# A third table buffer, weights in quarters, and three changes of order in an attention and expert kernel

**Profile.** How to read it: one execution, slowest core, us unless ns; L and a number is a source line. 1 busy time by engine, 2 the same in 40 slices (tenths; PEclk the granted TensorE clock), 3 DMA queues, 4 the chain that set the end, 5 groups by cost and what they waited for, 6 DMA issues and landing times.

```text
span 206.1 us, 4968 instructions; the slowest of 8 cores (201.1 to 206.1 us)
## 1 busy us (share of the span) xinstructions
PE 186.2 (90%) x1802; PEld 114.5 (56%) x1802; DVE 175.6 (85%) x373; ACT 129.9 (63%) x239; POOL 134.6 (65%) x154
## 2 busy tenths in 40 slices
PE   5777989998999968999999999999789999999993
PEld 5554546444544433544444434445358888888883
DVE  6986799999996949499799999999996668787885
ACT  2136478996996972798898998998874123223220
POOL 8654009999999896299899999999805281800000
PEclk9999999999999995799999999999999999999999
DMA  4406936386699997429836443510000000000001
GB/s 127 148 19 149 331 70 180 138 231 155 140 213 191 201 236 222 172 52 255 235 92 196 168 113 146 186 35 0 3 0 3 0 3 0 0 0 2 3 0 51
DMA packets 8258, 23.00 MB, mean 112 GB/s; under 512 B 1066, under 2 KB 2650, under 8 KB 8234
## 3 DMA queue, kind: packets, MB, share of 16 engines
q1 hardware_dynamic: 7946, 21.74, 37.8%
q10 hardware_dynamic: 288, 0.95, 1.8%
HBM read 21.29 MB, written 1.39 MB: 110 GB/s over the span
## 4 chain that ended last, share of the span: by engine, by line
PE 47%; ACT 13%; DMA 11%; DVE 10%; issue 10%; POOL 6%; ACTq 0%; SPq 0%; DVEq 0%; POOLq 0%
DMA tables<-bias_rows 8%; ACT prob L566 8%; PE ps L967 7%; PE ps L947 7%; PE ps L1092 6%; POOL prob L442 5%; DVE ps L694 4%; PE ps L929 4%; PE ps L1079 4%; PE ps L1081 3%; PE ps L1080 3%; DMA xq<-x_queries 3%; PE ps L886 3%; DVE prob L720 2%; ACT tables L536 2%
## 5 line engine op out<-in xcount | busy, mean ns | idle before, releaser
L442 POOL TENSOR_TENSOR prob<-prob,tables 128x512 f32<-128x512 f32 x68 | 99.5, 1491 | 10.4 <-ACT prob L566 10.1
L694 DVE CUSTOM_DVE_ANT_0 ps<-ps,tables 128x1024 f32<-128x1024 f32 x64 | 77.5, 1234 | 12.1 <-DMA tables<-bias_rows 6.3
L566 ACT ACTIVATE prob<-ps 128x512 f32<-128x512 f32 x128 | 73.0, 599 | 15.6 <-PE ps L952 9.1
L947 PE MATMUL ps<-qst,kst 98*128 98x512 bf16 x128 | 49.0, 389 | 4.7 <-ACT prob L566 2.1
L720 DVE TENSOR_TENSOR prob<-prob,tables 128x512 f32<-128x512 f32 x53 | 43.9, 838 | 0.0
L929 PE MATMUL ps<-kst,qst 72*128 72x512 bf16 x128 | 38.9, 387 | 2.6 <-DVE row_max L694 2.6
L967 PE MATMUL ps<-prob,vall 128*32 128x128 f32 x1024 | 35.6, 280 | 0.1
L967 PEld LDWEIGHTS ps<-prob,vall 128*32 128x32 f32 x1024 | 26.5, 111 | 12.7 <-issue 6.5
L947 PEld LDWEIGHTS ps<-qst,kst 98*128 98x128 bf16 x128 | 12.2, 97 | 33.5 <-ACT prob L566 20.8
L536 ACT ACTIVATE tables<-tables 128x704 f32<-128x704 f32 x32 | 25.0, 783 | 1.4 <-DMA tables<-bias_rows 0.8
L590 ACT ACTIVATE prob<-ps 128x512 f32<-128x512 f32 x16 | 9.6, 598 | 25.7 <-PE ps L1081 24.0
(11 more groups left out here) (135 smaller groups left out, 195.5 us busy)
## 6 DMA issues: line engine op xcount, KB each, us to landing
tables<-bias_rows SPq DMA_DIRECT2D x15, 704.0 KB, 6.3
kst<-k_planes SPq DMA_DIRECT2D x14, 144.0 KB
rest<-bias_rows SPq DMA_DIRECT2D x7, 256.0 KB, 5.0
w_raw<-w_gate SPq DMA_DIRECT2D x2, 512.0 KB, 8.6
w_raw<-w_up SPq DMA_DIRECT2D x2, 512.0 KB, 8.4
w_raw<-w_down SPq DMA_DIRECT2D x2, 512.0 KB, 8.5
qst<-q_planes SPq DMA_DIRECT2D x42, 24.0 KB
tables<-bias_rows ACTq DMA_DIRECT2D x1, 704.0 KB, 6.0
```

What stands on the lines that cost most here:

```text
L442: pool.tensor_tensor(prob[g % PROBS][:, :], prob[g % PROBS][:, :], etab[u % ETABS][:, k * P:k * P + QUERIES], ALU.mult).then_inc(pool_mult ...
L566: nc.scalar.activation(prob[g % PROBS][:, :], exp_ps[turn_of(g) % 2], ACT.Exp).then_inc(exp_done, 1)
L694: nc.vector.tensor_tensor_reduce(out=max_ps[a % 2], in0=max_ps[a % 2], in1=tab[u % 2][:, q * P:q * P + SEQ], scale=1.0, scalar=-3.0e38, op ...
L947: last = nc.tensor.matmul(exp_ps[turn_of(g) % 2], kst[u % 4][0:KROWS, k * P:(k + 1) * P], qst[u % 4][0:KROWS, :], start=True, stop=by(g) ! ...
```

**Starting point.**

| what | value |
|---|---|
| timed runs | 204.66 us median (204.18 to 206.64) |
| profiled execution, its own time | 207.86 us |
| span of its slowest core (core 2) | 206.1 us, mean granted clock 0.983 |
| spans of cores 0, 1, 3, 4, 7 | 202.0, 201.1, 201.4, 202.4, 201.8 us, clock 1.0 |
| spans of cores 5, 6 | 204.1, 204.6 us, clock 0.992 |
| busy, share of span: TensorE, VectorE, ScalarE, GpSimd | 90%, 85%, 63%, 65% |
| DMA in the span | 23.00 MB, mean 112 GB/s |
| share of the chain that ended last: loads of the raw tables | 8% |

**Computes.**

```python
x = x + attn(layernorm(x))      # 16 heads of 8; x is (4, 1024, 128)
x = x + ffn(layernorm(x))       # 8 experts of 256 hidden, top 2 by router

# attn: scores = q k^T / sqrt(8) + bias[h, i - j]; bias from a small MLP of sign(r) log1p(|r|)
#       softmax over keys, times v, then w_out and b_out
# ffn:  g = sigmoid(top-2 logits), normalised;
#       out = sum over e of g_e * ((silu(x w_gate[e]) * (x w_up[e])) w_down[e])
```

**Patch.** The raw tables get a third buffer; the load of table h + 3 follows that of head h + 3's queries and keys. The P chunk's bias product reads the raw table, and its separate loads of 256 KB go. The expert weights come in quarters (256 KB) over heads 2 to 13 instead of halves over heads 2 to 7. Head 0's first half of the keys is picked before the queries, and two of the three copies change engines. In the last head one chunk goes from D to P. The last expert's eight down products run all rows of its first hidden half, then all rows of its second.

```diff
-ETABS = 3
+TABS, ETABS = 3, 3
-WEIGHTS_LOADED, TAIL_LOADED = {2: (0, 0), 3: (1, 0), 4: (0, 1), 5: (1, 1), 6: (2, 0), 7: (2, 1)}, 8
+WEIGHTS_LOADED = {2 + p: (p % 2, p // 2) if p < 8 else (2, p - 8) for p in range(12)}
+TAIL_LOADED = 14
...
-LAST_BY = "DDDDDDDD"
+LAST_BY = "DDPDDDDD"
...
-        tables = sb("tables", [P, 2 + ETABS, TABW])
-        tab, etab = [tables[:, i, :] for i in range(2)], [tables[:, 2 + i, :] for i in range(ETABS)]
+        tables = sb("tables", [P, TABS + ETABS, TABW])
+        tab, etab = [tables[:, i, :] for i in range(TABS)], [tables[:, TABS + i, :] for i in range(ETABS)]
...
-            half = slice(part * EXPERTS // 2 * HID, (part + 1) * EXPERTS // 2 * HID)
-            sp.dma_start(w_raw[i][:, half], (w_gate, w_up, w_down)[i][:, half]).then_inc(w_loaded[i], 16)
+            cols = slice(part * W_COLS, (part + 1) * W_COLS)
+            sp.dma_start(w_raw[i][:, cols], (w_gate, w_up, w_down)[i][:, cols]).then_inc(w_loaded[i], 16)
...
                 for h in range(HEADS):
-                    if 1 <= h < HEADS - 2:
-
-                        sp.wait_ge(max_done, (h + 1) * QT)
-                        sp.wait_ge(etab_made, 2 * (h + 1))
-                        load_tab(sp, h + 2)
                     if h + 3 < HEADS:
...
                         if h >= 1:
                             sp.wait_ge(exp_scores, h * KC)
                         load_head(sp, h + 3)
-                    if h + 1 < HEADS and has_chunk_bias(h + 1):
-
-                        if h + 3 >= HEADS:
-                            sp.wait_ge(exp_scores, h * KC)
-                        load_chunk_bias(sp, h + 1)
+                        sp.wait_ge(max_done, (h + 1) * QT)
+                        sp.wait_ge(etab_made, 2 * (h + 1))
+                        if "P" in pattern(h):
+                            sp.wait_ge(exp_scores, h * KC + P_AT + 1)
+                        load_tab(sp, h + 3)
                     if h in WEIGHTS_LOADED:
                         load_weights(sp, *WEIGHTS_LOADED[h])
...
                 act.wait_ge(picked_in_ps, 1)
+                nc.scalar.copy(kst[0][0:SHIFT_AT_ROW, 0:512], pick_k_ps[0]).then_inc(picked, 1)
+                act.wait_ge(picked_in_ps, 2)
                 nc.scalar.copy(qst[0][0:SHIFT_AT_ROW, :], pick_q_ps).then_inc(picked, 1)
-                act.wait_ge(picked_in_ps, 3)
-                nc.scalar.copy(kst[0][0:SHIFT_AT_ROW, 512:1024], pick_k_ps[1]).then_inc(picked, 1)
...
-                act.wait_ge(max_done, QT)
-                act.wait_ge(etab_made, 2)
                 load_tab(act, 2)
...
-                dve.wait_ge(picked_in_ps, 2)
-                nc.vector.tensor_copy(kst[0][0:SHIFT_AT_ROW, 0:512], pick_k_ps[0]).then_inc(picked, 1)
+                dve.wait_ge(picked_in_ps, 3)
+                nc.vector.tensor_copy(kst[0][0:SHIFT_AT_ROW, 512:1024], pick_k_ps[1]).then_inc(picked, 1)
...
+                pick_rows(0, pick_k_ps[0], KEYS[0], plane_ready[KEYS[0]])
                 pick_rows(0, pick_q_ps, QS, plane_ready[QS])
-                pick_rows(0, pick_k_ps[0], KEYS[0], plane_ready[KEYS[0]])
                 pick_rows(0, pick_k_ps[1], KEYS[1], plane_ready[KEYS[1]])
...
                     if by(g) == "P":
-                        n = chunk_bias_before(u)
-                        pe.wait_ge(chunk_loaded[n % 2], (n // 2 + 1) * 16)
-                        last = nc.tensor.matmul(exp_ps[turn_of(g) % 2], ident[:, :], chunk_bias[n % 2][:, :],
-                                                start=False, stop=True)
+                        pe.wait_ge(tab_loaded[u % TABS], (u // TABS + 1) * 16)
+                        last = nc.tensor.matmul(exp_ps[turn_of(g) % 2], ident[:, :],
+                                                tab[u % TABS][:, k * P:k * P + QUERIES], start=False, stop=True)
...
+                def down_last():
+
+                    e = EXPERTS - 1
+                    for c in range(2):
+                        pe.wait_ge(hidden_ready, 2 * e + 1 + c)
+                        for q in range(QT):
+                            if c == 0 and q % 2 == 0:
+                                pe.wait_ge(added, (e - 2) * QT + q + 2)
+                            cols = slice(e * HID + c * P, e * HID + (c + 1) * P)
+                            last = nc.tensor.matmul(down_ps[(2 * e + q // 2) % 4][:, q % 2 * P:(q % 2 + 1) * P],
+                                                    hidden[e % HB][c][:, q * P:(q + 1) * P], w_raw[2][:, cols],
+                                                    start=c == 0 and q % 2 == 0, stop=c == 1 and q % 2 == 1)
+                            if c and q % 2:
+                                last.then_inc(down_ready, 1)
+
-                for m in range(2 * EXPERTS + DOWN_BEHIND):
+                for m in range(2 * EXPERTS + DOWN_BEHIND - 2):
...
+                down_last()
```

More of the change, by code:

```diff
@@ L81, in done_before @@
     return sum(by(i) == kind for i in range(g))
[L84 to L91, removed]
 def max_steps_at(g):
@@ L184, in build @@
         rden = [sb(f"rden{i}", [P, QT]) for i in range(2)]
-        chunk_bias = rest[1:3]
         tail_rden = sb("tail_rden", [P, 2, 2])
@@ L252, in build @@
         qk_loaded = [sem(f"qk_loaded{i}") for i in range(4)]
-        tab_loaded = [sem(f"tab_loaded{i}") for i in range(2)]
-        chunk_loaded = [sem(f"chunk_loaded{i}") for i in range(2)]
+        tab_loaded = [sem(f"tab_loaded{i}") for i in range(TABS)]
         max_scores, max_done = sem("max_scores"), sem("max_done")
@@ L310, in load_tab @@
             row = bias_rows[h, 0:TABW]
[L311 to L318, removed]
+            sp.dma_start(tab[h % TABS][:, :], bass.AP(row.tensor, row.offset, [[1, P], [1, TABW]]))\
+              .then_inc(tab_loaded[h % TABS], 16)
         def load_weights(sp, i, part):
-            half = slice(part * EXPERTS // 2 * HID, (part + 1) * EXPERTS // 2 * HID)
-            sp.dma_start(w_raw[i][:, half], (w_gate, w_up, w_down)[i][:, half]).then_inc(w_loaded[i], 16)
+            cols = slice(part * W_COLS, (part + 1) * W_COLS)
+            sp.dma_start(w_raw[i][:, cols], (w_gate, w_up, w_down)[i][:, cols]).then_inc(w_loaded[i], 16)
         with nc.Block() as block:
@@ L515, in _ @@
                 act.wait_ge(picked_in_ps, 1)
+                nc.scalar.copy(kst[0][0:SHIFT_AT_ROW, 0:512], pick_k_ps[0]).then_inc(picked, 1)
+                act.wait_ge(picked_in_ps, 2)
                 nc.scalar.copy(qst[0][0:SHIFT_AT_ROW, :], pick_q_ps).then_inc(picked, 1)
-                act.wait_ge(picked_in_ps, 3)
-                nc.scalar.copy(kst[0][0:SHIFT_AT_ROW, 512:1024], pick_k_ps[1]).then_inc(picked, 1)
                 def copy_weights(piece):
                     i, cols = piece % 2, slice(piece // 2 * W_COLS, (piece // 2 + 1) * W_COLS)
-                    act.wait_ge(w_loaded[i], (piece // W_PIECES + 1) * 16)
+                    act.wait_ge(w_loaded[i], (piece // 2 + 1) * 16)
                     nc.scalar.copy(w_high[i][:, cols], w_raw[i][:, cols]).then_inc(w_high_ready, 1)
@@ L530, in make_etab @@
                     if part == 0:
-                        act.wait_ge(tab_loaded[h % 2], (h // 2 + 1) * 16)
+                        act.wait_ge(tab_loaded[h % TABS], (h // TABS + 1) * 16)
                         if h >= ETABS:
@@ L535, in make_etab @@
                     cols = slice(part * EXP_COLS, (part + 1) * EXP_COLS)
-                    nc.scalar.activation(etab[h % ETABS][:, cols], tab[h % 2][:, cols], ACT.Exp).then_inc(etab_made, 1)
+                    nc.scalar.activation(etab[h % ETABS][:, cols], tab[h % TABS][:, cols], ACT.Exp).then_inc(etab_made, 1)
                 def copy_shift(h):
@@ L689, in take_max @@
                     if q == 0:
-                        dve.wait_ge(tab_loaded[u % 2], (u // 2 + 1) * 16)
+                        dve.wait_ge(tab_loaded[u % TABS], (u // TABS + 1) * 16)
                         if u >= 2:
@@ L694, in take_max @@
                     nc.vector.tensor_tensor_reduce(
-                        out=max_ps[a % 2], in0=max_ps[a % 2], in1=tab[u % 2][:, q * P:q * P + SEQ], scale=1.0,
+                        out=max_ps[a % 2], in0=max_ps[a % 2], in1=tab[u % TABS][:, q * P:q * P + SEQ], scale=1.0,
                         scalar=-3.0e38, op0=ALU.add, op1=ALU.max, accum_out=row_max[u % 2][:, q:q + 1])\
```

**Estimate beforehand.** Taking VectorE and GpSimd to bound the middle heads, it cut 6 and 1.2 us from the profiled core's 206.1 us, giving 198.9. With core 5 at about 202 and 1.8 us over span, it forecast 201.0 us, 198.6 to 203.4.

**Outcome.** Slower: a run takes 0.66% more time than it did.

The changed kernel takes 207.62 us (median of 20 runs, 206.06 to 222.04). The kernel before, run 20 times beside it, takes 206.53 us (its first three runs, 204.66, lay low). The ratio is 1.0066, 95% interval 1.0039 to 1.0094: slower by two thirds of a per cent.

The account below looks back on a forecast made before the run.

Parts of the forecast that it names:

- Table stalls of the middle heads and the clock's fall behind them go: Middle heads, slowest core: earlier table loads, no bias loads and smaller weight pieces end most stalls; span falls about 6 us.
- 1.2 us at the edges: Front key matmuls, last head's VectorE multiplies and last expert's down products: 0.4 us saved at each.
- The change takes nothing from the load of head 2's keys: Core 5, whose head 2 keys took 7.42 us to land, keeps that fault: 204.1 us becomes about 202.
- The rival: First head loads: table load issued beside them delays keys and tables on every run, costing 4.7 us; 208.2 us, slower 0.04.
- The base: Whole kernel's starting time: about 204.7 us in the rival's sum; the 201.0 us started from profiled spans.

Follow-up runs that it names:

- run 20: Not a label but part of "run 20 times": the kernel before, unchanged, timed 20 times beside the changed kernel; 206.53 us.

**Why the prediction was wrong.**

The main cause of the outcome: the change lets two 704 KB table loads (raw tables 2 and 3, counted from 0) run beside the 144 KB of keys of head 2, the first head whose keys are loaded from memory. On the slowest core the keys then took 7.39 us to land, TensorE waited 2.8 us for them and went on at the lower clock (0.65 between 36 and 44 us), and the slowest of eight cores is the time. On that core a store that landed late had also put off the issue of the keys by 1.8 us; but four cores that issued them as early as before still waited 0.3 to 2.3 us. With the first of these loads put behind the keys on their own queue and the second held until the keys had landed, the kernel took 204.57 us, 0.990 of before; as changed it took 1.0066 of before. With the second held as well, but the first tied again to its two old waits, it took 1.0021 in the same comparison as the 0.990, and three cores still waited 1.6 to 3.5 us for the keys.

- *Table stalls of the middle heads and the clock's fall behind them go: right, and mis-sized for most cores.* VectorE's table wait went from 6.3 us to none. On the core that had fallen before, from the transposes of head 2's shift (its row maxima, on their way into the queries) to those of the last head's it takes 97.8 us instead of 103.1: 5.3 us saved, 6 had been forecast. But a core at full clock before took 98.7 us with 2.8 us of the same waits, and one after takes 97.9: 0.8 us. There little was to be gained: GpSimd is busy 15.6 to 15.8 of 16 us in the undisturbed stretch 112 to 128 us, before and after.
- *1.2 us at the edges: wrong, it was about nothing.* Taking half of head 0's keys first did gain: from the issue of the keys' store to the first maximum 1.96 us instead of 2.50. The last head lost 0.3 us: VectorE did end earlier, but the added bias product (1.02 us on TensorE; ScalarE waited 0.69 us for it) held up the later exponentials (the last end 8.1 us after the head's shift, 7.6 before), and with them the values products that end the head. The last expert lost 0.2 us: only 4 of the 16 products (eight in the program, two records each) ran ahead of the last hidden block. With these two changes taken back the two stretches took 9.88 us instead of 10.15 and 39.96 us instead of 40.14. The timeline of a core at full clock after shows the last expert:

```profile
194.63 0.69 DVE L816 TENSOR_TENSOR tables<-ps,prob 128x512 f32<-128x512 f32 x1
...
194.79 0.61 PE L1081 MATMUL ps<-w_raw,tables 128*128 128x128 f32 x4
195.24 1.63 DVE L802 SCALAR_TENSOR_TENSOR y<-ps,ge,y 128x128 f32<-128x128 f32 x6
...
195.89 1.60 PE L1081 MATMUL ps<-w_raw,tables 128*128 128x128 f32 x12 [0.49 <-DVE y L802]
```

  The next ones write a bank that VectorE's sums of an earlier expert must free, VectorE makes those sums only after the last hidden block, and the rest stand behind them. The idle time was taken for free without asking what the moved work waits for.
- *The change takes nothing from the load of head 2's keys, so one core keeps its loss and the rest gain: the step that failed.* The change adds to that load. Two waits that cost little (before, ScalarE stood idle 0.61 us for the maxima on the slowest core) kept ScalarE from issuing table 2 ahead of the keys. Without them the issue moved from 28.15 to 26.21 us on the slowest core, and the key wait spread from one core to eight (0.3 to 3.0 us), with a fall of the clock on four.
- *The rival, "the third table's load ... delays keys and tables ..., TensorE starves and its clock falls": this is the mechanism,* and it had been given 0.04. It names one load, and there were two: with only table 3 held until the keys had landed the time came back to 0.9978 of before, and six cores still waited for the keys. Its 208.2 us lies near the measured 207.62 partly by luck: it stood on a base 1.8 us too low, and on the full 4.7 us of a stall that went away elsewhere.
- *The base.* The 201.0 us came from the profiled spans, but the chances of faster, same and slower, and the rival's sum, stood on the 204.66 us of three runs; 20 runs gave 206.53. That the time stayed within 2% (given 0.51) is no success of the sum: a new stall took the place of the old one.

Two places of the Trainium skill bear on this. The Trainium skill's page "DMA: Bandwidth & Descriptors", section "Issuing engines are not separate DMA queues", says that loads started by ScalarE and SyncE run on the same 16 DMA engines and interleave whichever engine started them. The traces agree: keys issued 0.4 us behind a table from the other queue were used 7.8 us after their issue (27.47 to 35.27 us), those ahead of a table on the same queue 5.9 us (27.42 to 33.36 us). The Trainium skill's page "TensorE: Matmul & The Clock Gate", section "What's actually happening", says that the throttled state is the default and that activity releases it. The trace agrees so far that the two score products that followed a wait of 2.8 us took 1.01 us at the lower level, 0.59 us elsewhere.

Open: how the 1.6% between the changed kernel and the one with table 2 behind the keys (two comparisons, so itself rough) splits between the two loads, as table 2 behind the keys without a hold on table 3 wasn't run. Open also: why a wait of 2.7 us left one core at full clock and 2.8 us didn't another, with table 2's two waits put back. And why some cores lose clock in the first 14 us: that was seen in the changed kernel (core 1) and on two cores each in the profiles of five of the six experiments, ahead of everything that was changed, and not in the one profile of the kernel before nor in that of the kernel with table 2 behind the keys. What these early falls add to the times wasn't separated.

**What to carry to other kernels.**

A wait that costs next to nothing may still be what keeps a big load behind a small urgent one; before it is taken out, list which loads are then in flight together and which of them is needed first, and give the order by the queue or by a wait on the urgent load itself. Where the time is that of the worst of many cores, a saving counts only if it reaches every core: a stall that now threatens all of them costs more than the same stall mended on one. Moved work is free only where its own waits end inside the gap.

**What the runs showed that was not expected.**

A wait of 2.8 us for one transfer cost the slowest core of the changed kernel nearly as much again after it was over. Core 2 was 3.5 us behind core 0 of the same execution when the late keys were first used (35.86 against 32.33 us), 6.0 us behind at the transposes of head 2's shift (47.92 against 41.91 us) and 5.8 us at the end (206.2 against 200.4 us), as TensorE went on at the lower level (granted clock 0.65 from 36 to 44 us) after the data was there. And how many cores lose clock differs between comparisons of the same kernel: of the kernel before, 28% of the cores on one chip and 59% on another were below full clock, while its time differed by little (206.8 and 206.58 us).
